# Experts' outputs and feed-forward output in token layout with one residual for both, on eight cores

## The chip, the cores and the metric

The kernel runs on all 8 cores of one Trainium2 chip. Each core computes 256 of the 2048 tokens, with no exchange between the cores. The time is device microseconds (us) of the slowest core, the median of several runs. A core has five engines with instruction streams of their own: PE (TensorE), DVE (VectorE), ACT (ScalarE), POOL (GpSimd) and SP, which here only issues transfers. They meet through semaphores. Matrix products read the on-chip memory (SBUF) and write the accumulators (PSUM); DVE and ACT read both, and POOL works here on SBUF alone.

## What is computed

With `x` of 2048 tokens by 128 channels:

```python
xn = _layernorm(x)
x = x + attn(xn) + moe(xn)

# attn(xn): a block with its own residual
x1  = xn + (flat * gate) @ out_w + out_b        # windowed attention, 16 heads of 8
xn2 = layernorm(x1) * ln2_g + ln2_b
attn = x1 + gelu(xn2 @ fc1_w + fc1_b) @ fc2_w + fc2_b

# moe(xn): 8 experts, weights w[t, e] of the two best, zero elsewhere
act = (clip(up) + 1) * glu(gate)                # per expert, 128 inner channels
moe = sum_e w[t, e] * (act_e @ down_proj_e + down_bias_e)
```

Each query attends to the offsets 0 to 32 and 48, 64, 96, 128, 192 back; a core therefore also reads the 256 tokens ahead of its own. The result is the sum of `x`, `x1`, the feed-forward output with its bias, and the experts' sum.

## The kernel before

Everything is in float32 and written by hand per engine: the order of the lines in a block is the order in which that engine issues them, and every wait is explicit. Nothing loops over tiles of data; a core's 256 tokens are two tiles of 128 (`OWN_TILES`), and all weights are resident.

The first part (to about 29 us) is the layer norm, queries, keys and values, the near scores (33 offsets, four banks), the far scores, the router, and the experts' first product (`experts_in`, L829). `late_consts` (`cl`) is one transfer of constants, and `xt` is another that brings the core's own `x` with channels on the partitions. POOL, after it has ranked the router's values (L277 to L281), adds `xt` and `xn_t` into `base` (L285), then adds the output bias to `xn` (`xn_b`, L287).

The second part is the one that the change rewrites. The order of the engines there:

- DVE: divides the heads' outputs, multiplies experts 0 and 1 by their gates (`times_gate`, L580, on `th` and `up`, both in SBUF), mixes the heads (`mix_t`, L690), clips expert 4 (`clip`, L570), gates experts 2, 3, 4; then `x1` (L698, from PSUM and `xn_b`), its statistics (L702, L705), `clip(5)`, `clip(6)`, the reciprocal (L710), `times_gate(5)`, `z2` of both tiles (L714), `times_gate(6)`, half of `h2_t` (L718), `clip(7)`, `times_gate(7)`, and at the end the sum (L725) and the two output adds (L730).
- POOL: `times_weight(e)` for the experts 0 to 7 in a row (L315), `act_w = th * w_rep`, each as soon as DVE has gated that expert.
- PE: the product of the mixed heads and `out_w` with tokens on the partitions (L915, for `x1`), the same product again with channels on the partitions, accumulated into the experts' sum (L918), `experts_out(0)` to `(4)` (L842), the transposes of `z2` (L924), `experts_out(5)`, the first feed-forward product (L932), `experts_out(6)` and `(7)`, the second feed-forward product (L941).
- ACT: `up`, `th`, the square root, the other half of `h2_t` (L461), and the four GELUs (L465).

Before the change, the experts' sum in bank `B_ACC` has channels on the partitions and 256 tokens in the free dimension: `down_sb[:, e, :]` is the stationary operand and `act_w[:, e, :]` the moving one. A float32 product is two matmul instructions, each with a weight load of its own.

Of the kernel before, what the change touches and what calls it, by code (L numbers as in the profile page):

```python
# [5 lines left out]
CORES = 8  # L6
TOKENS, D = 2048, 128
OWN = TOKENS // CORES
HALO = 256
COLS = HALO + OWN  # L10
TILES, OWN_TILES = COLS // 128, OWN // 128
# [18 lines left out]
FF, EXPERTS, INNER = 512, 8, 128  # L30
# [15 lines left out]
C_G1, C_B1, C_G2, C_B2, C_BQ, C_BK, C_BV, C_BG, C_OB, C_F2B = range(10)  # L46
# [11 lines left out]
C_OBR = C_FAR + OWN_TILES * NFAR * HEADS  # L58
N_L = C_OBR + D


def build(nc, x_own, x_halo, xt, first_consts, w_first, w_gate, late_consts, router, gate_up, down, down_bias, fc1, fc2, out_w, out, w_rows):
    fp32 = mybir.dt.float32
    ALU, ACT, AX = mybir.AluOpType, mybir.ActivationFunctionType, mybir.AxisListType

    with ExitStack() as ctx:
        def sb(name, shape, dt=fp32):
            return ctx.enter_context(nc.sbuf_tensor(name, shape, dt))
# [5 lines left out]
        xo = sb("xo", [128, OWN_TILES * D + 128])  # L74
        xh = sb("xh", [128, (TILES - OWN_TILES) * D])
        xt_sb = sb("xt_sb", [128, OWN])
        ca = sb("ca", [128, N_A])
# [3 lines left out]
        cl = sb("cl", [128, N_L])  # L81
        wr = sb("wr", [128, EXPERTS])
        gu = sb("gu", [128, EXPERTS, 2 * INNER])
        down_sb = sb("down_sb", [128, EXPERTS, D])
        db = sb("db", [EXPERTS, D])
        fc1_sb = sb("fc1_sb", [128, FF])
        fc2_sb = sb("fc2_sb", [128, FC, D])
        outw = sb("outw", [128, D])
        ident = xo[:, X_ID:X_ID + 128]
        cb = wa[:, 3 * D:]  # L90
        wg, q_row, kv_row = wgr[:, 0:D], wgr[:, D:2 * D], wgr[:, 2 * D:4 * D]


        out_bias = sb("out_bias", [128, 1])
        warm = sb("warm", [128, 512], mybir.dt.bfloat16)
# [16 lines left out]
        xn_t = sb("xn_t", [128, OWN])  # L112
        base = sb("base", [128, OWN])
        kbd = sb("kbd", [128, HG, BLOCK + OWN])
# [23 lines left out]
        mix_t = sb("mix_t", [128, OWN])  # L138
# [18 lines left out]
        hid = sb("hid", [128, FC, OWN])  # L157
        y_t = sb("y_t", [128, OWN])

        ps = ctx.enter_context(nc.psum_tensor("ps", [128, 8 * 512], fp32))  # L160

        def bank(b, c0=0, c1=512):
            return ps[:, 512 * b + c0:512 * b + c1]
# [11 lines left out]

        names = ("xo_in xh_in wa_in wg_in cl_in warm_done opened band_done kbd_dve kbd_act ca_in wr_in gu_in0 gu_in1 down_in db_in fc1_in fc2_in outw_in xt_in stored "
                 "dve_chain pool_chain consts_done row_zero kbd_zero zeroed stats_done aggr_done "
# [4 lines left out]
                 "h2_b fc1_ps hid_done fc2_ps outs_ps sum_done y_done w_tr wt_done w_stored wrep_in0 wrep_in1 gu_ps u_done th_done "  # L182
                 "u_clip u_clip_pool gu_act act_done base_done xnb_done").split()
        S = {n: sem(n) for n in names}

        with nc.Block() as block:

            @block.sync
            def _(sp):
                half = EXPERTS // 2  # L190
                sp.dma_start(xo[:], x_own).then_inc(S["xo_in"], 16)
                sp.dma_start(wa[:], w_first).then_inc(S["wa_in"], 16)
                sp.dma_start(ca[:], first_consts).then_inc(S["ca_in"], 16)
                sp.dma_start(wgr[:, 0:3 * D], w_gate).then_inc(S["wg_in"], 16)
                sp.dma_start(wr[:], router).then_inc(S["wr_in"], 16)
                sp.dma_start(cl[:], late_consts).then_inc(S["cl_in"], 16)
                sp.dma_start(gu[:, 0:half, :], gate_up[:, 0:half, :]).then_inc(S["gu_in0"], 16)
                sp.dma_start(xt_sb[:], xt).then_inc(S["xt_in"], 16)
                sp.dma_start(gu[:, half:, :], gate_up[:, half:, :]).then_inc(S["gu_in1"], 16)


                sp.wait_ge(S["far_ev"], 2)
                tiles = kvf[:].rearrange("p s k n -> p s (k n)")
                for d, first, n in SHIFTS:
                    k, start = 4 * ((HALO - d) // 128), (HALO - d) % 128
                    to = slice(first, first + 4 * n - 3, 4)
                    sp.dma_start(tiles[0:128 - start, to], tiles[start:128, k:k + 4 * n - 3:4]
                                 ).then_inc(S["far_shift"], 16)
                    sp.dma_start(tiles[128 - start:128, to], tiles[0:start, k + 4:k + 4 * n + 1:4]
                                 ).then_inc(S["far_shift"], 16)  # L210


                sp.dma_start(down_sb[:], down).then_inc(S["down_in"], 16)
                sp.dma_start(db[:], down_bias).then_inc(S["db_in"], 16)
                sp.dma_start(outw[:], out_w).then_inc(S["outw_in"], 16)
                sp.dma_start(fc1_sb[:], fc1).then_inc(S["fc1_in"], 16)
                sp.wait_ge(S["wt_done"], 1)
                sp.dma_start(w_rows, w_t[:]).then_inc(S["w_stored"], 16)
                sp.wait_ge(S["w_stored"], 16)
                for n, experts in enumerate((slice(0, half), slice(half, EXPERTS))):  # L220
                    rows = w_rows[experts].rearrange("e n -> (e n)").unsqueeze(0).to_broadcast([128, half * OWN])
                    sp.dma_start(w_rep[:, experts].rearrange("p e n -> p (e n)"), rows).then_inc(S[f"wrep_in{n}"], 16)


                sp.dma_start(fc2_sb[:], fc2).then_inc(S["fc2_in"], 16)
                sp.wait_ge(S["y_done"], 2)
                sp.dma_start(out[:, 128:], y_t[:, 128:]).then_inc(S["stored"], 16)
                sp.wait_ge(S["stored"], 16 * 2)

            @block.gpsimd  # L230
            def _(pool):
# [26 lines left out]
                gub = cb[:, C_GU:C_GU + 2 * EXPERTS].rearrange("p (e h) -> p h e", h=2)  # L258
                P.tensor_tensor(out_bias[:], cb[:, C_OB:C_OB + 1], cb[:, C_F2B:C_F2B + 1], ALU.add)
                P.tensor_scalar(up_bias[:], gub[:, 1, :], 1.0, None, ALU.add).then_inc(S["consts_done"], 1)  # L260
                link(P.memset(vbd[:], 0.0))
                for j in range(J):
                    last = P.memset(vbd[32 * j:32 * j + 32, :, :, BLOCK + j], 1.0)
                    if j < J - 1:
# [17 lines left out]
                                ).then_inc(S["rank_done"], 1)  # L282
                pool.wait_ge(S["xt_in"], 16)
                pool.wait_ge(S["xnt_done"], 1)
                P.tensor_tensor(base[:], xt_sb[:], xn_t[:], ALU.add).then_inc(S["base_done"], 1)  # L285
                pool.wait_ge(S["xn_done"], OWN_TILES)
# [49 lines left out]
                far_values(0)  # L336
                for e in range(EXPERTS):
                    times_weight(e)

            @block.scalar  # L340
            def _(act):
# [125 lines left out]
                act.wait_ge(S["y_done"], 1)  # L467
                A.dma_start(out[:, 0:128], y_t[:, 0:128]).then_inc(S["stored"], 16)

            @block.vector  # L470
            def _(dve):
# [241 lines left out]
                for t in range(OWN_TILES):  # L713
# [8 lines left out]

                dve.wait_ge(S["base_done"], 1)
                dve.wait_ge(S["outs_ps"], 1)
                V.scalar_tensor_tensor(out=base[:], in0=bank(B_ACC, 0, OWN), scalar=out_bias[:], in1=base[:], op0=ALU.add,  # L725
                                       op1=ALU.add).then_inc(S["sum_done"], 1)
                dve.wait_ge(S["sum_done"], 1)
                for t in range(OWN_TILES):
                    dve.wait_ge(S["fc2_ps"], t + 1)
                    V.tensor_tensor(y_t[:, 128 * t:128 * t + 128], bank(B_FC2[t], 0, 128), base[:, 128 * t:128 * t + 128],  # L730
                                    ALU.add).then_inc(S["y_done"], 1)

            @block.tensor
            def _(pe):
# [98 lines left out]
                def open_sum():  # L833

                    pe.wait_ge(S["wt_done"], 1)
                    pe.wait_ge(S["db_in"], 16)
                    pe.wait_ge(S["down_in"], 16)
                    E.matmul(bank(B_ACC, 0, OWN), db[:], w_t[:], start=True, stop=False, skip_group_check=True)

                def experts_out(e):  # L840
                    pe.wait_ge(S["act_done"], e + 1)
                    return E.matmul(bank(B_ACC, 0, OWN), down_sb[:, e, :], act_w[:, e, :], start=False,  # L842
                                    stop=(e == EXPERTS - 1), skip_group_check=True)

# [72 lines left out]
                last.then_inc(S["attn_ps"], 1)  # L917
                E.matmul(bank(B_ACC, 0, OWN), outw[:], mix_t[:], start=False, stop=False, skip_group_check=True)  # L918
                for e in range(5):
# [18 lines left out]
                for t in range(OWN_TILES):  # L938
                    for f in range(FC):
                        pe.wait_ge(S["hid_done"], f + 1)  # L940
                        last = E.matmul(bank(B_FC2[t], 0, 128), fc2_sb[:, f, :], hid[:, f, 128 * t:128 * t + 128],  # L941
                                        start=(f == 0), stop=(f == FC - 1))
                    last.then_inc(S["fc2_ps"], 1)
# [82 lines left out]
```

## Time and profile before

| what | value |
|---|---|
| median of 3 runs (lowest to highest) | 46.06 us (45.98 to 48.19) |
| the profiled execution | 46.14 us |
| its span, slowest core (core 4) | 44.4 us |
| spans of the eight cores | 43.6 to 44.4 us |
| granted TensorE clock | 0.999 to 1.000 on every core |
| busy on core 4: PE, DVE, ACT, POOL | 36.0, 32.9, 27.2, 25.7 us |
| shares of the chain of waits: DVE, PE | 50%, 20% |

The span runs from a core's first to its last instruction; the 1.7 us between it and the profiled time lie around it. Busy shares are means over the whole span and don't say what bounds a stage: for that one reads the chain of waits, which follows the last instruction back to whatever released each step, and then the timeline of one engine in the stage in question. In a timeline row the first number is the start and the second the length, both in us; where a row stands for several instructions ("x2"), the length is from the start of the first to the end of the last. What stands in brackets is the idle time ahead of it and what ended it.

### The profile page before, as it was taken

What the parts mean: (1) busy time and instruction counts of PE and PEld (TensorE: products, weight loads), DVE (VectorE), ACT (ScalarE), POOL (GpSimd) and SP (SyncE); (2) the same over time, 40 slices, a digit from 0 to 9 for tenths busy, and PEclk for the clock granted to TensorE, in tenths of its full rate; (3) what the DMA queues carried; (4) which work ended last, traced back from release to release, by engine and by line L of the source; (5) the groups of instructions that cost most, each with busy time, mean ns of one, the idle gap of its engine ahead of it and who ended that gap; (6) DMA issues with size and microseconds to landing.
All of it is one profiled execution on the core that took longest, in us unless ns stands there. A gap on an engine that the chain in (4) does not pass through costs nothing.

```text
span 44.4 us, 1033 instructions; the slowest of 8 cores (43.6 to 44.4 us)
## 1 busy us (share of the span) xinstructions
PE 36.0 (81%) x360; PEld 25.1 (57%) x360; DVE 32.9 (74%) x92; ACT 27.2 (61%) x59; POOL 25.7 (58%) x46
## 2 busy tenths in 40 slices
PE   0999749999997899779999956949988928999800
PEld 0331135698885869378699626617944224889700
DVE  2000995979969899999999799999999998304310
ACT  0930218979859697972960799995892864690000
POOL 5700058987006799999999299816799266510000
PEclk9999999999999999999999999999999999999999
DMA  0299797699806988968710788841000000000021
GB/s 0 66 268 214 225 239 148 155 182 267 360 30 143 269 237 208 78 89 304 254 46 17 288 270 259 163 144 52 15 0 0 7 0 0 15 0 0 0 65 54
DMA packets 3622, 5.69 MB, mean 128 GB/s; under 512 B 528, under 2 KB 2592, under 8 KB 3616
## 3 DMA queue, kind: packets, MB, share of 16 engines
q1 hardware_dynamic: 3328, 5.42, 47.5%
q10 hardware_dynamic: 288, 0.20, 1.8%
q8 instruction: 3, 0.05, 0.7%
q14 instruction: 3, 0.02, 0.2%
HBM read 4.55 MB, written 0.14 MB: 106 GB/s over the span
## 4 chain that ended last, share of the span: by engine, by line
DVE 50%; PE 20%; issue 9%; DMA 8%; POOL 4%; ACT 3%; POOLq 0%; DVEq 0%
DMA xo<-in_x_own 8%; PE ps L932 4%; DVE prob_t L565 4%; PE ps L941 4%; DVE sfar L624 4%; DVE th L580 3%; PE ps L842 3%; DVE nmax L554 3%; DVE ofar L662 3%; DVE kvf L543 2%; DVE kbd L537 2%; PE ps L752 2%; DVE z L714 2%; PE ps L829 2%; DVE prod L642 2%
## 5 line engine op out<-in xcount | busy, mean ns | idle before, releaser
L829 PE MATMUL ps<-xn_t,gu 128*128 128x256 f32 x32 | 8.1, 391 | 0.8 <-ACT th L410 0.8
L315 POOL TENSOR_TENSOR act_w<-th,w_rep 128x256 f32<-128x256 f32 x8 | 6.2, 786 | 3.7 <-DVE th L580 3.7
L829 PEld LDWEIGHTS ps<-xn_t,gu 128*128 128x128 f32 x32 | 5.7, 189 | 1.9 <-issue 1.2
L739 PE MATMUL ps<-warm 128*128 128x512 bf16 x12 | 4.7, 533 | 1.2 <-DVE warm L483 1.2
L842 PE MATMUL ps<-act_w,down_sb 128*128 128x256 f32 x16 | 4.7, 399 | 0.3 <-POOL act_w L315 0.2
L795 PE MATMUL ps<-kbd,qm 128*128 128x256 f32 x16 | 3.9, 388 | 0.4 <-ACT ps L360 0.4
L416 ACT ACTIVATE up<-ps,up_bias 128x256 f32<-128x256 f32 x8 | 3.8, 486 | 0.7 <-PE ps L829 0.7
L580 DVE SCALAR_TENSOR_TENSOR th<-th,up 128x256 f32<-128x256 f32 x8 | 4.1, 545 | 0.1
L410 ACT ACTIVATE th<-ps,wa 128x256 f32<-128x256 f32 x8 | 3.7, 494 | 0.0
L842 PEld LDWEIGHTS ps<-act_w,down_sb 128*128 128x128 f32 x16 | 2.7, 189 | 1.7 <-POOL act_w L315 1.5
L405 ACT ACTIVATE prob<-prob 128x512 f32<-128x512 f32 x4 | 2.5, 631 | 1.8 <-DVE prob L559 1.7
L739 PEld LDWEIGHTS ps<-warm 128*128 128x128 bf16 x12 | 1.4, 128 | 3.7 <-issue 1.6
L795 PEld LDWEIGHTS ps<-kbd,qm 128*128 128x128 f32 x16 | 2.9, 189 | 1.0 <-ACT qm L389 0.6
L297 POOL TENSOR_TENSOR prod<-q_tok,kvf 128x640 f32<-128x640 f32 x2 | 3.1, 1557 | 0.1
L870 PE MATMUL ps<-vbd,prob_t 128*32 128x36 f32 x128 | 2.5, 200 | 0.6 <-ACT vbd L424 0.6
L870 PEld LDWEIGHTS ps<-vbd,prob_t 128*32 128x32 f32 x128 | 2.2, 112 | 1.3 <-ACT vbd L424 0.9
L495 DVE BATCH_NORM_STATS2 stats<-xo 128x6 f32<-128x128 f32 x2 | 0.5, 284 | 3.3 <-DMA xo<-in_x_own 3.3
L565 DVE STREAM_TRANSPOSE prob_t<-prob 128x512 f32<-128x512 f32 x4 | 2.8, 694 | 0.0
L559 DVE TENSOR_TENSOR prob<-ps,nmax 128x512 f32<-128x512 f32 x4 | 2.7, 673 | 0.0
L554 DVE TENSOR_REDUCE nmax<-ps 128x8 f32<-128x512 f32 x4 | 2.7, 668 | 0.0
L303 POOL TENSOR_TENSOR prod<-expo,kvf 128x640 f32<-128x640 f32 x1 | 1.9, 1865 | 0.9 <-ACT expo L448 0.9
L570 DVE TENSOR_SCALAR up<-up 128x256 f32<-128x256 f32 x6 | 2.4, 405 | 0.0
(138 smaller groups left out, 82.3 us busy)
## 6 DMA issues: line engine op xcount, KB each, us to landing
gu<-in_gate_up SPq DMA_DIRECT2D x2, 512.0 KB, 8.1
w_rep<-w_rows SPq DMA_DIRECT2D x2, 512.0 KB, 5.8
kvf<-kvf SPq DMA_DIRECT2D x3, 192.0 KB, 3.0
down_sb<-in_down SPq DMA_DIRECT2D x1, 512.0 KB, 6.8
fc_sb<-in_fc SPq DMA_DIRECT2D x2, 256.0 KB, 6.8
ca<-in_first_consts SPq DMA_DIRECT2D x1, 256.0 KB, 5.0
wa<-in_w_first SPq DMA_DIRECT2D x1, 211.0 KB, 4.3
cl<-in_late_consts SPq DMA_DIRECT2D x1, 196.0 KB, 6.1
```

Source lines behind the costliest of these rows:

```text
L297: P.tensor_tensor(heads_prod[:, t], q_tok[:, t, :].rearrange("p (h d) -> p h d", d=HD).unsqueeze(1).to_broadcast([128, NFAR, HEADS, HD]), ...
L315: P.tensor_tensor(act_w[:, e, :], th[:, e, :], w_rep[:, e, :], ALU.mult).then_inc(S["act_done"], 1)
L410: A.activation(th[:, e, :], bank(B_GU[e % len(B_GU)], 0, OWN), ACT.Gelu_apprx_sigmoid, bias=col(C_GU + 2 * e)).then_inc(S["th_done"], 1)
L416: A.activation(up[:, e, :], bank(B_GU[e % len(B_GU)], OWN, 2 * OWN), ACT.Identity, bias=up_bias[:, e:e + 1]).then_inc(S["u_done"], 1)
L554: V.tensor_reduce(nmax[:, SC_BLOCKS * b:SC_BLOCKS * b + SC_BLOCKS, :], sc[b], AX.X, ALU.max, negate=True).then_inc(S["near_max"], 1)
L565: V.transpose(prob_t[:, SC_BLOCKS * b:SC_BLOCKS * b + SC_BLOCKS].rearrange("p s g w -> p (s g w)"), prob[:, b, :]).then_inc(S["probt_done" ...
L580: V.scalar_tensor_tensor(out=th[:, e, :], in0=th[:, e, :], scalar=TOP, in1=up[:, e, :], op0=ALU.min, op1=ALU.mult).then_inc(S["gu_act"], 1)
L739: last = E.matmul(bank(b), warm[:, 0:128], warm[:], start=True, stop=True, skip_group_check=True)
L795: last = E.matmul(sc[b][:, i].rearrange("p g w -> p (g w)"), qm[:, s].rearrange("p j r -> p (j r)"), kbd[:, :, BLOCK * s:BLOCK * s + WINDO ...
L829: last = E.matmul(bank(B_GU[e % len(B_GU)], OWN * half, OWN * half + OWN), gu[:, e, INNER * half:INNER * half + INNER], xn_t[:], start=Tru ...
L842: return E.matmul(bank(B_ACC, 0, OWN), down_sb[:, e, :], act_w[:, e, :], start=False, stop=(e == EXPERTS - 1), skip_group_check=True)
L870: last = E.matmul(O_NEAR[32 * g:32 * g + 32, t, VB * hg:VB * hg + VB], prob_t[:, s, hg, BLOCK * half:BLOCK * half + BLOCK], vbd[:, s + hal ...
```

## The change

The experts' sum and the second feed-forward product get tokens on the partitions: the stationary and the moving operand change places, so each becomes one product per tile of 128 tokens. The product of mixed heads and `out_w` into the experts' sum (L918) goes; in its place the residual takes `x1` itself, which already holds `xn`, the attention output and its bias. POOL forms `xf = x + fc2_b` early, where `base` was formed, and, between `times_weight(4)` and `times_weight(5)`, `rest = x1 + xf`. DVE adds the experts' sum to `rest` at the end. The transfer `xt` goes, the constants `cl` get 128 more columns (the bias of the second feed-forward product in rows), the small add `out_bias` (L259) goes, and the output is stored with tokens in rows, so that each half is one contiguous piece.

```diff
-                sp.dma_start(xt_sb[:], xt).then_inc(S["xt_in"], 16)
...
-                sp.dma_start(out[:, 128:], y_t[:, 128:]).then_inc(S["stored"], 16)
+                sp.dma_start(out[128:, :], y_t[:, 1, :]).then_inc(S["stored"], 16)
...
-                P.tensor_tensor(out_bias[:], cb[:, C_OB:C_OB + 1], cb[:, C_F2B:C_F2B + 1], ALU.add)
...
-                pool.wait_ge(S["xt_in"], 16)
-                pool.wait_ge(S["xnt_done"], 1)
-                P.tensor_tensor(base[:], xt_sb[:], xn_t[:], ALU.add).then_inc(S["base_done"], 1)
+                P.tensor_tensor(xf[:], xo[:, 0:OWN_TILES * D].rearrange("p (t n) -> p t n", t=OWN_TILES),
+                                cl[:, C_F2R:C_F2R + D].unsqueeze(1).to_broadcast([128, OWN_TILES, D]), ALU.add
+                                ).then_inc(S["xf_done"], 1)
...
-                for e in range(EXPERTS):
+                for e in range(5):
+                    times_weight(e)
+                pool.wait_ge(S["xf_done"], 1)
+                pool.wait_ge(S["x1_read"], 1)
+                P.tensor_tensor(rest[:], x1[:], xf[:], ALU.add).then_inc(S["rest_done"], 1)
+                for e in range(5, EXPERTS):
                     times_weight(e)
...
-                A.dma_start(out[:, 0:128], y_t[:, 0:128]).then_inc(S["stored"], 16)
+                A.dma_start(out[0:128, :], y_t[:, 0, :]).then_inc(S["stored"], 16)
...
-                dve.wait_ge(S["base_done"], 1)
+                dve.wait_ge(S["rest_done"], 1)
                 dve.wait_ge(S["outs_ps"], 1)
-                V.scalar_tensor_tensor(out=base[:], in0=bank(B_ACC, 0, OWN), scalar=out_bias[:], in1=base[:], op0=ALU.add,
-                                       op1=ALU.add).then_inc(S["sum_done"], 1)
+                V.tensor_tensor(rest[:], bank(B_ACC, 0, OWN_TILES * D).rearrange("p (t c) -> p t c", c=D), rest[:], ALU.add
+                                ).then_inc(S["sum_done"], 1)
...
-                    V.tensor_tensor(y_t[:, 128 * t:128 * t + 128], bank(B_FC2[t], 0, 128), base[:, 128 * t:128 * t + 128],
-                                    ALU.add).then_inc(S["y_done"], 1)
+                    V.tensor_tensor(y_t[:, t, :], bank(B_FC2[t], 0, D), rest[:, t, :], ALU.add
+                                    ).then_inc(S["y_done"], 1)
...
-                    E.matmul(bank(B_ACC, 0, OWN), db[:], w_t[:], start=True, stop=False, skip_group_check=True)
+                    for t in range(OWN_TILES):
+                        E.matmul(bank(B_ACC, D * t, D * t + D), w_t[:, 128 * t:128 * t + 128], db[:], start=(t == 0),
+                                 stop=False, skip_group_check=True)
...
-                    return E.matmul(bank(B_ACC, 0, OWN), down_sb[:, e, :], act_w[:, e, :], start=False,
-                                    stop=(e == EXPERTS - 1), skip_group_check=True)
+                    for t in range(OWN_TILES):
+                        last = E.matmul(bank(B_ACC, D * t, D * t + D), act_w[:, e, 128 * t:128 * t + 128], down_sb[:, e, :],
+                                 start=False, stop=False, skip_group_check=True)
+                    return last
...
-                E.matmul(bank(B_ACC, 0, OWN), outw[:], mix_t[:], start=False, stop=False, skip_group_check=True)
...
-                        last = E.matmul(bank(B_FC2[t], 0, 128), fc2_sb[:, f, :], hid[:, f, 128 * t:128 * t + 128],
+                        last = E.matmul(bank(B_FC2[t], 0, D), hid[:, f, 128 * t:128 * t + 128], fc2_sb[:, f, :],
                                         start=(f == 0), stop=(f == FC - 1))
...
-                               (far if core else far_start).reshape(128, -1), rows(a["L0_attn_out_b"])], axis=1)
+                               (far if core else far_start).reshape(128, -1), rows(a["L0_attn_out_b"]), rows(a["L0_attn_fc2_b"])], axis=1)
...
-    return np.concatenate([r.results[c]["y"].T for c in range(CORES)]).reshape(1, TOKENS, D)
+    return np.concatenate([r.results[c]["y"] for c in range(CORES)]).reshape(1, TOKENS, D)
```

## Rows read from the trace of the kernel before

**Rows 1.** Chain of waits, core 4, its last 12 us (start us, length us, what)

```profile
32.09 1.27 DVE th L580 x2
...
36.36 0.44 PE ps L924 x2
36.80 0.43 PE ps L842 x2
...
37.40 1.97 PE ps L932 x8
39.36 0.86 PE ps L842 x4
40.22 1.80 PE ps L941 x16
```

**Rows 2.** Timeline of POOL, single instructions of the weighting

```profile
31.12 0.77 POOL L315 TENSOR_TENSOR act_w<-th,w_rep 128x256 f32<-128x256 f32 x1
...
33.92 0.72 POOL L315 TENSOR_TENSOR act_w<-th,w_rep 128x256 f32<-128x256 f32 x1
...
35.46 0.76 POOL L315 TENSOR_TENSOR act_w<-th,w_rep 128x256 f32<-128x256 f32 x1 [0.82 <-DVE th L580]
...
36.72 0.72 POOL L315 TENSOR_TENSOR act_w<-th,w_rep 128x256 f32<-128x256 f32 x1 [0.50 <-DVE th L580]
```

**Rows 3.** Timeline of DVE, the same operations with POOL idle and busy

```profile
24.57 0.29 DVE L570 TENSOR_SCALAR up<-up 128x256 f32<-128x256 f32 x1
...
29.81 0.42 DVE L580 SCALAR_TENSOR_TENSOR th<-th,up 128x256 f32<-128x256 f32 x1
...
30.88 0.43 DVE L570 TENSOR_SCALAR up<-up 128x256 f32<-128x256 f32 x1
...
31.23 0.94 DVE L580 SCALAR_TENSOR_TENSOR th<-th,up 128x256 f32<-128x256 f32 x1
...
33.29 0.41 DVE L698 TENSOR_TENSOR x<-ps,xn_b 128x256 f32<-128x256 f32 x1
...
34.43 0.56 DVE L570 TENSOR_SCALAR up<-up 128x256 f32<-128x256 f32 x2
...
34.99 0.40 DVE L580 SCALAR_TENSOR_TENSOR th<-th,up 128x256 f32<-128x256 f32 x1
...
35.56 0.74 DVE L714 TENSOR_SCALAR z<-x,mv,rs 128x128 f32<-128x128 f32 x1
...
37.06 0.54 DVE L570 TENSOR_SCALAR up<-up 128x256 f32<-128x256 f32 x1
```

**Rows 4.** Timeline of PE, single stretches

```profile
26.99 1.97 PE L829 MATMUL ps<-xn_t,gu 128*128 128x256 f32 x8 [0.83 <-ACT th L410]
...
31.56 0.60 PE L918 MATMUL ps<-mix_t,outw 128*128 128x256 f32 x2
...
40.06 1.95 PE L941 MATMUL ps<-hid,fc_sb 128*128 128x128 f32 x16
```

**Rows 5.** Groups by line: weight loads of the experts' second product (busy us, mean ns)

```profile
L842 PEld LDWEIGHTS ps<-act_w,down_sb 128*128 128x128 f32 x16 | 2.7, 189 | 1.7 <-POOL act_w L315 1.5
```

**Rows 6.** Timeline of all engines, the issue of `cl` and the router

```profile
3.06 0.43 SPq L196 DMA_DIRECT2D cl<-in_late_consts  x1
...
12.05 0.17 DVE L586 TENSOR_TENSOR logit<-ps,cl 128x16 f32<-128x16 f32 x1
...
15.53 0.73 POOL L285 TENSOR_TENSOR base<-xt_sb,xn_t 128x256 f32<-128x256 f32 x1
15.61 0.69 DVE L606 SCALAR_TENSOR_TENSOR rank<-rank,logit 128x16 f32<-128x16 f32 x1 [0.28 <-POOL rank L281]
...
16.22 0.74 POOL L287 TENSOR_TENSOR xn_b<-xn,cl 128x256 f32<-128x256 f32 x1
```

**Rows 7.** Transfers: KB, us from issue to landing

```profile
cl<-in_late_consts SPq DMA_DIRECT2D x1, 196.0 KB, 6.1
...
y<-y_t SPq DMA_DIRECT2D x1, 64.0 KB, 1.6
```

More of the change, by code:

```diff
@@ L58, with build @@
 C_OBR = C_FAR + OWN_TILES * NFAR * HEADS
-N_L = C_OBR + D
-def build(nc, x_own, x_halo, xt, first_consts, w_first, w_gate, late_consts, router, gate_up, down, down_bias, fc1, fc2, out_w, out, w_rows):
+C_F2R = C_OBR + D
+N_L = C_F2R + D
+def build(nc, x_own, x_halo, first_consts, w_first, w_gate, late_consts, router, gate_up, down, down_bias, fc1, fc2, out_w, out, w_rows):
     fp32 = mybir.dt.float32
@@ L75, in build @@
         xh = sb("xh", [128, (TILES - OWN_TILES) * D])
-        xt_sb = sb("xt_sb", [128, OWN])
         ca = sb("ca", [128, N_A])
@@ L91, in build @@
         wg, q_row, kv_row = wgr[:, 0:D], wgr[:, D:2 * D], wgr[:, 2 * D:4 * D]
-        out_bias = sb("out_bias", [128, 1])
         warm = sb("warm", [128, 512], mybir.dt.bfloat16)
@@ L112, in build @@
         xn_t = sb("xn_t", [128, OWN])
-        base = sb("base", [128, OWN])
+        xf = sb("xf", [128, OWN_TILES, D])
+        rest = sb("rest", [128, OWN_TILES, D])
         kbd = sb("kbd", [128, HG, BLOCK + OWN])
@@ L157, in build @@
         hid = sb("hid", [128, FC, OWN])
-        y_t = sb("y_t", [128, OWN])
+        y_t = sb("y_t", [128, OWN_TILES, D])
         ps = ctx.enter_context(nc.psum_tensor("ps", [128, 8 * 512], fp32))
@@ L174, in build @@
         N_TOK = bank(B_NTOK, 0, OWN_TILES * HEADS).rearrange("p (t n) -> p t n", t=OWN_TILES)
-        names = ("xo_in xh_in wa_in wg_in cl_in warm_done opened band_done kbd_dve kbd_act ca_in wr_in gu_in0 gu_in1 down_in db_in fc1_in fc2_in outw_in xt_in stored "
+        names = ("xo_in xh_in wa_in wg_in cl_in warm_done opened band_done kbd_dve kbd_act ca_in wr_in gu_in0 gu_in1 down_in db_in fc1_in fc2_in outw_in stored "
                  "dve_chain pool_chain consts_done row_zero kbd_zero zeroed stats_done aggr_done "
@@ L182, in build @@
                  "h2_b fc1_ps hid_done fc2_ps outs_ps sum_done y_done w_tr wt_done w_stored wrep_in0 wrep_in1 gu_ps u_done th_done "
-                 "u_clip u_clip_pool gu_act act_done base_done xnb_done").split()
+                 "u_clip u_clip_pool gu_act act_done xf_done rest_done xnb_done").split()
         S = {n: sem(n) for n in names}
@@ L1012 @@
         arrays = {"x_own": np.concatenate(tiles, axis=1), "x_halo": np.concatenate([halo[0:128], halo[128:]], axis=1),
-                  "xt": own.T, "first_consts": first_consts(core), "w_first": shared["w_first"],
+                  "first_consts": first_consts(core), "w_first": shared["w_first"],
                   "w_gate": shared["w_gate"], "late_consts": late_consts(core),
@@ L1020 @@
            for k, v in in_maps[0].items()]
-    y = nc.dram_tensor("y", (D, OWN), mybir.dt.float32, kind="ExternalOutput").ap()
+    y = nc.dram_tensor("y", (OWN, D), mybir.dt.float32, kind="ExternalOutput").ap()
     w_rows = nc.dram_tensor("w_rows", (EXPERTS, OWN), mybir.dt.float32, kind="Internal").ap()
```

## The prediction

> **What bounds the kernel now.** I read the chain of waits first, because the change touches little but the last third. From 32 us on it alternates: DVE gates the experts 3 and 4, forms `x1` and its statistics, clips, and normalises `z2`; from the transposes of `z2` (36.36 us) to the end it is PE without a pause worth naming: two transposes, expert 5, eight matmuls of the first feed-forward product, four of experts 6 and 7, sixteen of the second product [rows 1]. So before 36.3 us a microsecond counts if it lies on DVE, after it if it lies on PE. POOL is on neither stretch, and has a hole of 0.82 us ahead of `act_w(5)`, which is where the new add is put [rows 2].
>
> Then I read POOL's and DVE's timelines against each other, because POOL's adds and DVE's operations lie side by side there. The same clip takes 0.29 us with POOL idle and 0.54 us beside an `act_w`; the same gating takes 0.42 and 0.94 [rows 3]. The ends tell why: `act_w(1)` runs from 31.12 to 31.89, and the gating that started at 31.23 ends at 32.17, 0.28 after it; `act_w(6)` ends at 37.44, and the clip that started at 37.06 ends at 37.60, 0.16 after it; `act_w(5)` ends at 36.22, and the second `z2` at 36.30 [rows 2, 3]. A DVE operation that takes all its tensors from SBUF is held until POOL's two-input operation is over. `x1`, which reads PSUM, is not: 0.41 us with POOL busy [rows 3]. POOL's operation is hardly lengthened by it, at 0.72 to 0.77 [rows 2].
>
> **The change part by part.**
>
> *The new add on POOL (`rest`).* Its waits cost nothing: `x1` is there at 33.70, and POOL comes to it when `act_w(4)` ends, at 34.64 [rows 2, 3]. Behind it are queued `act_w(5)` to `(7)`. For its length I take 0.77, that of `act_w(1)`, since the sequence there is the same: an `act_w` right ahead of it (0.03 us overlapped) and a clip of DVE waiting at the boundary [rows 2, 3]. So it runs from 34.61 to 35.38. There the clip that was waiting at the boundary (30.88 to 31.31) got through, and the next DVE operation was held. The same here: `clip(5)`, started at 34.43, passes; `clip(6)` is held to 35.38 and ends 0.16 later, at 35.54. Now both clips are through at 34.99 [rows 3]. That is 0.55 us later. Reciprocal, gating of expert 5, `act_w(5)` and `z2` follow each other as now (POOL can't start `act_w(5)` ahead of that gating), so `z2`, the transposes and all of PE behind them move by 0.55.
>
> The bounds: if both clips pass and only the gating of expert 5 is held, it ends 0.28 after the add, at 35.66 in place of 35.39 (34.99 and 0.40 [rows 3]): 0.27 us. If the add is granted only when `clip(5)` is through, about 0.16 after `act_w(4)`, at 34.80, it ends 0.72 later, at 35.52, and `clip(6)` at 35.68: 0.69 us. I take 0.55, which rests on the boundary at 31.12 to 31.31, where POOL's add was not put back.
>
> The Trainium skill ("SBUF — State Buffer", section "Who interferes with whom") states that GpSimd shares a port pair with VectorE, and that a VectorE instruction with two SBUF inputs, or one in a two-port mode, and a GpSimd instruction that reads SBUF shut each other out for the whole instruction, the first to start having it. That speaks against an add placed in POOL's hole, as the rows do; by "the first to start", `clip(5)` (waiting since 34.43) would come ahead of the add, which is the 0.69 above, so the total would be 46.06 + 0.69 + 0.04 = 46.79. The boundary at 31.12 does not show POOL put back so far, so I stay with the row.
>
> *Experts' outputs.* Per expert four matmuls of 128 columns for two of 256. Of 256 columns four take 0.86 in the chain, of 128 columns sixteen take 1.80, 0.1125 each, with a weight load each [rows 1]. For experts 6 and 7, on the path: 8 x 0.1125 = 0.90 against 0.86, +0.04. By the row's own length (1.95 / 16 = 0.122 [rows 4]) it would be 0.98, +0.12; by equal columns per time, 0. Expert 5 adds 0.02, hidden: PE stands from 37.23 to 37.40 waiting for `h2_t` [rows 1]; without that cover it costs 0.02. Experts 0 to 4 are fed by POOL at one per 0.75 us or more and need 0.45 each.
>
> *The second product of the mixed heads (L918)* gives PE 0.43 to 0.60 us back at 31.56 [rows 4]. Nothing of it reaches the end: the product that `x1` waits for is ahead of it, `x1` starts at 33.29 behind DVE's gatings [rows 1, 3], and what follows on PE waits for POOL's `act_w`. I count 0.
>
> *The second feed-forward product* keeps its 16 matmuls of 128 columns with 16 loads: 0. Its stationary operand is now `hid`, but the wait for `hid` stood ahead of load and matmul before too. *The last sum* reads PSUM and one tensor and ends well ahead of the first output tile. *The opening product* with the down bias becomes four for two, ahead of a wait of PE for ACT of 0.83 us [rows 4]: 0, and 4 x 0.1225 - 2 x 0.215 = 0.06 without that cover.
>
> *POOL's early add (`xf`).* The same shape as `xn_b`, which also repeats a row of constants: 0.74 against the 0.73 of `base` [rows 6]. `base` already holds the rank on DVE, 0.69 us for 16 elements, and `xf` stands at the same place: 0.01, taken as 0. The bound on the other side is 0 as well, since `xf` can't start before the ranks are out. The small `out_bias` gone ahead of it moves only work that then waits for the router.
>
> *Transfers.* `xt` goes with its issue on SP, so the second half of `gate_up` starts about one issue (0.43 us [rows 6]) earlier; `cl` grows by 64 KB to 260 KB. It takes 6.1 us now for 196 KB from an issue at 3.06 [rows 6, 7]; by its own mean rate 64 KB are 2.0 us at the very most, a landing at 11.2, and its first reader that counts is the router's sum on DVE at 12.05 [rows 6]. Take 0. The stores keep 64 KB in 512-byte pieces, now one contiguous block: 1.6 us now [rows 7]. The trace of before shows no contiguous store; I take 0 and give it 0.2 either way, since it is the same size from the same queue.
>
> **Sum.** 0.55 + 0.04 = 0.59. The profiled execution goes from 46.14 to 46.73 (span 44.4 to 45.0); it lies 0.08 above the median, so the median goes from 46.06 to 46.65 us, 1.3% slower. That is within 2%, about what a measurement of this kernel can tell from no change.
>
> **The rivals.**
>
> *The hole takes the add.* POOL's 0.82 us hole [rows 2] is as long as the add; if DVE is not held by it, or POOL does all the yielding, the only cost left is PE's: 46.06 + 0.04 = 46.10, not slower to speak of. For it: the hole is there on the row. Against: every `act_w` beside which DVE had a pure SBUF operation held it [rows 2, 3]. It decides at 34.64: whether `clip(6)` ends by 35.0.
>
> *Weight loads bind.* The loads of L842 are recorded at 189 ns [rows 5]. If, with new weights for every 128 columns, that is the pace, experts 6 and 7 take 8 x 0.189 = 1.51, +0.65, and expert 5 4 x 0.189 = 0.76, of which 0.33 - 0.17 = 0.16 shows. With the hold: 46.06 + 0.55 + 0.65 + 0.16 = 47.42, over 2% slower. Against it stands the second feed-forward product, which runs at 0.1125 per pair of load and matmul on the same shape [rows 1]. It decides from a load pace above 0.1125.
>
> *The early end gives something back.* A store that lands 0.2 sooner, with the least hold: 46.06 + 0.27 + 0 - 0.2 = 46.13. I count it into the first case's range.
>
> **How the numbers follow.** The hold as worked out has 0.7: 46.65, its own range 46.13 (least hold, faster store) to 46.87 (0.69 and 0.12). The hole that takes the add 0.12: 46.10. Loads that bind 0.08: 47.42. The remaining 0.10 is for what the trace does not show, on both sides, more of it above. The range from 46.05 to 46.90 covers the first two cases and leaves out about 2 in 10. Slower by over 2% (above 46.98): the loads' 0.08 and 0.07 of the rest. Faster by over 2%: 0.02, as nothing on the path is removed. Within: 0.83.
>
> **What the profile would show.** If right: `rest` on POOL from the end of `act_w(4)`, 0.7 to 0.8 us long, without idle ahead of it; one of the two clips at some 0.8 us, ending about 0.16 after `rest`; gating, `act_w(5)` and `z2` in the same spacing, later by 0.4 to 0.7; the matmuls of experts 6 and 7 at 0.11 us each; the front of the chain unchanged to 34.4 us. Wrong would be: clips of 0.28 us beside `rest`; matmuls of the experts at 0.19; `cl` as what DVE waits for ahead of the router's sum; a granted clock under the 1.000 of now in the stretch where PE now stands longer; or an output transfer far from 1.6 us.

## The result and the profile after

The changed kernel takes 48.02 us, median of 4 runs, against 46.11 for the kernel before: a ratio of 1.0386, 95% interval 1.0276 to 1.0496. It is slower by three times what was forecast, and outside the range.

The profiled execution took 47.96 us. The cores come first; each row is a span and the mean granted TensorE clock, here of a core of usual length, the next longest, and the slowest.

```profile
core 0: 44.1 us, clock 1.000
core 1: 44.8 us, clock 1.000
...
core 7: 46.2 us, clock 0.963
```

Seven cores lie at 44.1 to 44.8 us, where before had 43.6 to 44.4: half a microsecond more, about what the sum had said. The eighth has a clock of 0.963 and sets the time. It is not one bad core: in the four executions a core with a mean clock under 0.97 occurred each time, seven times in 32, on cores 2, 5, 6 and 7, while the median span of the others was 44.4 us. (Executions with such a core occur for the kernel before too, 2 of 13 beside the first experiments, and ratios leave disturbed runs out; so the share of executions with such a core is given below beside the ratio.)

The chain of waits of core 7, over the stretch of [rows 1]:

```profile
32.97 0.35 DVE x L701
...
34.11 0.34 DVE up L573 x2
34.46 0.60 issue
35.05 0.15 DVE rs L713
...
36.51 0.44 PE ps L930 x2
36.94 0.45 PE ps L848 x4
37.39 0.15 issue
37.54 3.18 PE ps L938 x8
40.72 1.35 PE ps L848 x8
42.07 1.80 PE ps L947 x16
```

Two rows differ much from before: the "issue" ahead of the reciprocal, 0.60 us where the chain before has

```profile
34.85 0.06 issue
```

and the first feed-forward product, 3.18 us in place of 1.97 for the same eight matmuls. (In "issue" the engine waits for nothing that the profile shows.) The timeline of POOL, DVE and PE on the same core explains the first:

```profile
34.03 1.10 DVE L573 TENSOR_SCALAR up<-up 128x256 f32<-128x256 f32 x2
...
34.21 0.77 POOL L339 TENSOR_TENSOR rest<-x,xf 128x256 f32<-128x256 f32 x1
...
34.32 0.81 DVE L573 TENSOR_SCALAR up<-up 128x256 f32<-128x256 f32 x1
...
35.60 0.76 POOL L313 TENSOR_TENSOR act_w<-th,w_rep 128x256 f32<-128x256 f32 x1 [0.63 <-DVE th L583]
...
36.51 0.44 PE L930 MATMUL ps<-xo,z 128*128 128x128 f32 x2 [1.50 <-DVE z L717]
```

The two clips take 1.10 us for 0.56 [rows 3], the second of them 0.81 by itself; they end at 35.13, 0.15 after the add. PE, whose work ahead of the transposes still ends 0.97 us after the clips begin, now stands 1.50 us. In the kernel before the same row of PE's timeline (core 4) has 0.97:

```profile
36.36 0.44 PE L924 MATMUL ps<-xo,z 128*128 128x128 f32 x2 [0.97 <-DVE z L714]
```

The granted clock by stretch (us; busy us and count of PE, PE's loads, DVE, ACT, POOL; then PEclk, the granted clock as a share of 2.4 GHz, the transfers' share and GB/s) explains the second:

```profile
34.00:36.50 2.50, 1.01 (x7) 0.65 (x6) 2.50 (x9) 1.69 (x3) 1.74 (x3) 1.00 0.04 10
...
37.40:38.00 0.60, 0.46 (x2) 0.47 (x3) 0.49 (x2) 0.04 (x1) 0.18 (x1) 1.00 0.00 0
38.00:39.00 1.00, 1.00 (x4) 0.80 (x4) 0.26 (x1) 0.48 (x1) 0.66 (x1) 0.57 0.00 0
39.00:40.00 1.00, 1.00 (x4) 0.82 (x3) 0.00 (x0) 0.57 (x2) 0.07 (x1) 0.50 0.00 0
...
41.50:42.00 0.50, 0.50 (x6) 0.50 (x5) 0.00 (x0) 0.00 (x0) 0.00 (x0) 0.95 0.00 0
```

From about 38 to 41.5 us PE runs at 0.50, the 1.2 GHz level, though it is busy all through; on this core it fell after the stand, not in it. On core 1, whose clock stayed, the same products take what they took before:

```profile
37.80 1.96 PE L938 MATMUL ps<-h_t,fc_sb 128*128 128x256 f32 x8
...
39.60 1.05 PE L848 MATMUL ps<-down_sb,act_w 128*128 128x128 f32 x8
...
40.49 1.95 PE L947 MATMUL ps<-fc_sb,hid 128*128 128x128 f32 x16
```

On core 7 the fall costs 3.18 - 1.97 = 1.21 in the first feed-forward product and 1.35 - 0.90 = 0.45 in the outputs of experts 6 and 7. Of these 1.66 us, 1.4 reach the time: the next longest core stands at 44.8.

How much of the change is not the clock's is read from the clips on, by the last output add, here of core 1 and of core 4 before:

```profile
42.48 0.29 DVE L733 TENSOR_TENSOR y_t<-ps,rest 128x128 f32<-128x128 f32 x1 [0.53 <-PE ps L947]
```

```profile
42.05 0.29 DVE L730 TENSOR_TENSOR y_t<-ps,base 128x128 f32<-128x128 f32 x1 [0.53 <-PE ps L941]
```

From the start of the two clips (34.28 on core 1, 34.43 before) to the end of this add it is 8.49 us, for 7.91 before. Read in the same way on every core, the trace of before has 7.91 or 7.92 on all eight, the changed kernel 8.47 to 8.49 on the seven whose clock stayed, and 10.15 on core 7. So the forecast of 0.59 is met with 0.57 on seven cores, and the clock adds 1.67 on the eighth.

The front is as forecast, and no store is faster: `xf` takes 0.73 where `base` took 0.73 [rows 6], `cl` lands 5.6 us after its issue, and the stores 1.6:

```profile
15.14 0.73 POOL L281 TENSOR_TENSOR xf<-xo,cl 128x256 f32<-128x256 f32 x1
```

```profile
cl<-in_late_consts SPq DMA_DIRECT2D x1, 260.0 KB, 5.6
...
y<-y_t SPq DMA_DIRECT2D x1, 64.0 KB, 1.6
```

### The profile page after: what moved, and what is told of

The parts are those of the page before. It is cut to its first block, busy times and chain, and to the rows that moved or that the text cites. A ratio compares the mean times of both kernels' runs of the same rounds, so it can differ in the third digit from the quotient of the medians.

```text
span 46.2 us, 1064 instructions; the slowest of 8 cores (44.1 to 46.2 us)
## 1 busy us (share of the span) xinstructions
PE 37.0 (80%) x376; PEld 27.6 (60%) x376; DVE 33.4 (72%) x92; ACT 27.4 (59%) x59; POOL 26.2 (57%) x46
## 3 DMA queue, kind: packets, MB, share of 16 engines
q1 hardware_dynamic: 3184, 5.35, 45.3%
## 4 chain that ended last, share of the span: by engine, by line
DVE 48%; PE 23%; issue 9%; DMA 7%; POOL 4%; ACT 3%; POOLq 0%; DVEq 0%
DMA xo<-in_x_own 7%; PE ps L938 7%; DVE prob_t L568 4%; PE ps L947 4%; PE ps L848 4%; DVE sfar L627 4%; DVE th L583 3%; DVE nmax L557 3%; DVE ofar L665 3%; DVE kvf L546 2%; DVE kbd L540 2%; PE ps L755 2%; DVE z L717 2%; PE ps L832 2%; DVE prob L562 2%
## 5 line engine op out<-in xcount | busy, mean ns | idle before, releaser
L848 PE MATMUL ps<-down_sb,act_w 128*128 128x128 f32 x32 | 5.4, 307 | 0.6 <-POOL act_w L313 0.6
L848 PEld LDWEIGHTS ps<-down_sb,act_w 128*128 128x128 f32 x32 | 4.8, 216 | 1.4 <-POOL act_w L313 1.2
L938 PE MATMUL ps<-h_t,fc_sb 128*128 128x256 f32 x8 | 3.2, 568 | 0.1
L468 ACT ACTIVATE hid<-ps,wa 128x256 f32<-128x256 f32 x4 | 1.9, 477 | 1.9 <-PE ps L938 1.9
L573 DVE TENSOR_SCALAR up<-up 128x256 f32<-128x256 f32 x6 | 2.9, 497 | 0.0
```

Source lines behind the costliest of these rows:

```text
L848: last = E.matmul(bank(B_ACC, D * t, D * t + D), act_w[:, e, 128 * t:128 * t + 128], down_sb[:, e, :], start=False, stop=False, skip_group ...
L938: E.matmul(bank(B_FC1[f], 0, OWN), fc1_sb[:, 128 * f:128 * f + 128], h2_t[:], start=True, stop=True).then_inc(S["fc1_ps"], 1)
```

## The experiments

Theory A: the add on POOL holds a clip of DVE for 0.55 us; that delays `z2`, so PE stands longer, and on some cores its granted clock then falls in the products behind. Rivals: the token layout, with twice the matmuls and loads in the experts' outputs, draws the clock down or costs by itself (B); the new transfers and the early add cost (C).

**The add behind the last weighting.** Everything of the change stays but the place of the add.

```diff
-                for e in range(5):
+                for e in range(EXPERTS):
                     times_weight(e)
                 pool.wait_ge(S["xf_done"], 1)
                 pool.wait_ge(S["x1_read"], 1)
                 P.tensor_tensor(rest[:], x1[:], xf[:], ALU.add).then_inc(S["rest_done"], 1)
-                for e in range(5, EXPERTS):
-                    times_weight(e)
```

> The changed kernel with the add of the residual on POOL moved behind the last of the experts' weightings. Theory A (the add holds DVE's clip, so PE stands longer ahead of the transposes of z2, 1.50 us in place of 0.97, and on some core the granted clock then falls from 2.4 to 1.2 GHz inside the feed-forward product): the two clips together take 0.56 us again and not 1.10, PE stands 0.97 us, the clock stays at 1.000 on all cores, time 46.0 to 46.3 us, ratio 0.995 to 1.005. Theory B (the token layout itself, with twice the matmuls and weight loads, draws the clock down or costs by itself): still 47.5 us or more with a core under 0.97. Theory C (it is the new transfers and the early add): unchanged at 47.5 to 48.

Measured: 46.37 us (46.0 to 46.3 expected), median of 10, beside 46.33 for the kernel before; ratio 1.000, interval 0.996 to 1.004. A core under 0.97 in 2 of 10 executions, beside before's 2 of 13. Two more, at 47.34 and 47.38 us, have every clock at 1.000 and a long core 5 (45.5 and 45.6 us); what made them long is not shown, but the clock is not the only thing that does. Its timeline on the slowest core:

```profile
34.41 0.57 DVE L571 TENSOR_SCALAR up<-up 128x256 f32<-128x256 f32 x2
...
36.34 0.44 PE L928 MATMUL ps<-xo,z 128*128 128x128 f32 x2 [0.96 <-DVE z L715]
...
38.86 0.73 POOL L339 TENSOR_TENSOR rest<-x,xf 128x256 f32<-128x256 f32 x1
...
40.34 0.43 DVE L726 TENSOR_TENSOR rest<-ps,rest 128x256 f32<-128x256 f32 x1 [2.24 <-PE ps L846]
```

The clips are back at 0.57 and PE's stand at 0.96. The add runs at 38.86 to 39.59, in a stretch in which DVE does nothing, and is there 0.75 us ahead of the sum that needs it. From the clips to the last output add all eight cores take 7.94 or 7.95 us, 0.03 more than before, which is what the rest of the change costs in this stretch; the other 0.54 of the 0.57 was the add's place. B and C fall: layout, transfers, early add and the dropped product come to nothing together, to within the 0.4% of the interval.

**Filling PE's stand.** The add stays where the change put it. `zeros(n, b)` issues `n` matmuls of 512 columns on a tile of zeros into accumulator bank `b`; nobody reads what they write.

```diff
                 for e in range(5):
                     experts_out(e)
+                zeros(5, 5)
```

> The changed kernel with five matmuls on zeros (512 columns each, 0.21 us) behind the fifth expert's output on PE, so that PE stands some 0.4 us in place of 1.50; the add stays where it is. Theory A: the hold of DVE stays (clips 1.10 us together) but the clock does not fall: 1.000 on all cores, 46.5 to 46.8 us, ratio 1.010 to 1.016. Theory B (more matmuls and loads draw the clock down): the same fall or a worse one, 47.5 us or more. Theory D (the hold costs nothing by itself, all is the clock): 46.1.

Measured: 46.87 (46.5 to 46.8 expected), median of 4, ratio 1.0138, interval 1.0049 to 1.0227; 46.66 in the profiled execution, no core under 0.97 in three of four.

```profile
34.43 1.10 DVE L573 TENSOR_SCALAR up<-up 128x256 f32<-128x256 f32 x2
...
34.61 0.77 POOL L339 TENSOR_TENSOR rest<-x,xf 128x256 f32<-128x256 f32 x1
...
36.91 0.44 PE L931 MATMUL ps<-xo,z 128*128 128x128 f32 x2 [0.41 <-DVE z L717]
...
37.94 1.96 PE L939 MATMUL ps<-h_t,fc_sb 128*128 128x256 f32 x8
```

The hold is all there (1.10), PE stands 0.41 us, and the feed-forward product takes 1.96. So useless matmuls make the changed kernel faster by the difference of the two ratios, 0.025 or 1.1 us (the two intervals don't meet), and what is left, 0.0138 or 0.64 us, is the hold with the layout: it does cost, so theory D of the expectation falls too. The prediction said 0.59; by the interval of the ratio the cost lies between 0.2 and 1.0 us. The traces are the better measure of its size: 0.54 on the clips, and 8.47 to 8.49 us on all eight cores from the clips to the last output add, as on the seven cores of the changed kernel. One of the four executions, at 49.71, still has two cores under 0.97.

**The add alone, in the kernel before.** The result of this add is read by nobody.

```diff
-                for e in range(EXPERTS):
+                for e in range(5):
+                    times_weight(e)
+                pool.wait_ge(S["x1_read"], 1)
+                P.tensor_tensor(extra[:], x1[:], xn_b[:], ALU.add)
+                for e in range(5, EXPERTS):
                     times_weight(e)
```

> The kernel before with one operation more: POOL adds x1 and xn_b into a tile that nobody reads, at the place where the change puts its add; all layouts are the old ones. Theory A: clips 1.10 us together, PE stands 1.50 us ahead of the transposes, a core or two per execution with a clock near 0.963 and a span of 45.5 to 46.3, time 47.3 to 48.1, ratio 1.03 to 1.045. Theory B (the layout is the cause): at most 46.7, all clocks at 1.000.

Measured: 48.18, median of 5 (47.17 to 48.23), beside 46.33; no ratio was formed for this run. In four of the five a core lay under 0.97, 15 of 40 cores in all and up to five at once where one or two were expected, at 47.82 to 48.23 us; the profiled execution is the fifth, at 47.17, with every clock at 1.000:

```profile
34.94 1.10 DVE L575 TENSOR_SCALAR up<-up 128x256 f32<-128x256 f32 x2
...
35.11 0.77 POOL L341 TENSOR_TENSOR extra<-x,xn_b 128x256 f32<-128x256 f32 x1
...
37.40 0.44 PE L929 MATMUL ps<-xo,z 128*128 128x128 f32 x2 [1.50 <-DVE z L719]
```

The same hold and the same stand of 1.50 us, with all layouts old, on six of the eight cores (on the other two POOL's weightings come later and PE stands less). That the clock fell after it is seen in the other four executions, by their clocks alone. (This core is late by some 0.5 us from its first transfer on, which is why 47.17 lies above the 46.7 of the hold alone.)

**PE stands without any hold.** One product of PE is moved, nothing is added.

```diff
-                for e in range(5):
+                for e in range(4):
                     experts_out(e)
...
+                experts_out(4)
                 experts_out(5)
```

> The kernel before with the output product of expert 4 on PE put behind the transposes of z2, beside that of expert 5; no operation more or less. PE then stands from about 34.4 to 36.36, near 1.9 us, with DVE and POOL as before, and 0.43 us of matmuls come onto the path, of which 0.17 is hidden. Theory A (it is PE's standing that the clock answers to, whatever the cause): +0.26 where the clock stays, and some 1.2 to 1.7 us more on a core where it falls, so 47.4 to 48.2 us, with a core under 0.97 in most executions. If the clock has nothing to do with PE's standing: 46.3 to 46.4 and 1.000 everywhere.

Measured: 47.66, median of 4, ratio 1.0277, interval 1.0197 to 1.0357; a core under 0.97 in all four executions, 12 of 32 cores. The slowest core:

```profile
34.23 0.57 DVE L570 TENSOR_SCALAR up<-up 128x256 f32<-128x256 f32 x2
...
36.17 0.44 PE L924 MATMUL ps<-xo,z 128*128 128x128 f32 x2 [1.66 <-DVE z L714]
...
37.75 3.14 PE L933 MATMUL ps<-h_t,fc_sb 128*128 128x256 f32 x8
```

The clips are not held, PE stands 1.66 us, and the feed-forward product takes 3.14. The 12 cores include an execution in which the four cores of one die lay at 0.853 to 0.944 together; without it they are 8 of 24. The 0.26 us that moving the product was expected to cost is not there: cores whose clock stayed take 7.94 or 7.95 us from the clips to the last output add, for 7.91, and have a median span of 43.95, for 44.1 in the kernel before beside it. The two fallen cores take 9.56 and 9.63. So the loss is the clock's, and it is PE's standing that the clock answers to, whatever made PE stand.

**An earlier `x1`.** Built on the late add: `x1` ahead of the gating of expert 4, `z2` ahead of the gatings of 4 and 5 and of `clip(6)`, the outputs of experts 4 to 7 behind the first feed-forward product.

```diff
                 times_gate(3)
-                times_gate(4)
...
                 clip(5)
-                clip(6)
...
-                times_gate(5)
                 dve.wait_ge(S["rs2_done"], 1)
...
-                times_gate(6)
+                times_gate(4)
                 dve.wait_ge(S["z2_tr"], 1)
...
+                clip(6)
+                times_gate(5)
+                times_gate(6)
                 clip(7)
```

> A version meant to beat both: the token layout with the add of the residual behind the last weighting (as in the run of the late residual), and on DVE x1 moved ahead of the gating of expert 4, z2 ahead of the gatings of experts 4 and 5 and of clip 6; on PE the outputs of experts 4 to 7 all behind the first feed-forward product. Theory A (the last third is a chain of DVE, then PE; what stands ahead of z2 on DVE moves the end): x1 some 0.85 us earlier, z2 at about 34.7 in place of 36.3, the first feed-forward product at about 35.9; PE then carries two more experts behind it, and the weighting of expert 7 ends at about 39.5, so the end moves by only 0.2 to 0.6 us: 45.5 to 45.9, if PE's stand stays short enough for a clock of 1.000. Rival: the chain of gatings and weightings on DVE and POOL takes over as the bound and the time is 46.0 to 46.6.

Measured: 46.56 (45.5 to 45.9 expected), median of 12, ratio 0.9965, interval 0.9905 to 1.0026: no difference that can be told. Cores whose clock stayed have a median span of 43.5 us, where the kernel before, run beside it, has 43.9; but in 9 of 12 executions a core lay under 0.97. Its trace, on a core with a clock of 1.000:

```profile
34.22 0.60 DVE L712 TENSOR_SCALAR z<-x,mv,rs 128x128 f32<-128x128 f32 x2
...
34.88 0.44 PE L928 MATMUL ps<-xo,z 128*128 128x128 f32 x2 [0.23 <-DVE z L712]
...
35.95 1.97 PE L935 MATMUL ps<-h_t,fc_sb 128*128 128x256 f32 x8 [0.63 <-DVE h_t L716]
...
37.75 2.20 PE L846 MATMUL ps<-down_sb,act_w 128*128 128x128 f32 x16
```

The feed-forward product starts 1.4 us sooner, PE then carries two more experts, and 0.4 is left at the end. Some of the 1.4 goes to the two experts, 0.89 by 0.111 us a matmul. Some more is waiting: the sixteen matmuls of the experts take 2.20 us, where the 1.05 of eight and eight more at 0.111 would be 1.94, and the loads of the last four wait for POOL's last weighting. So the rival, that the weightings take over, holds for some 0.25 us (an estimate from these rows). The time of 46.56, inside the rival's range, is the fallen cores': their spans are 44.4 us and up. PE's stand is now in pieces, 0.23 and 0.63 us, with 0.49 ahead of expert 2.

**The late add with fillers.** Three matmuls on zeros behind expert 4's output, on the first experiment's kernel.

```diff
                 for e in range(5):
                     experts_out(e)
+                zeros(3, 5)
```

> The changed kernel with the add behind the last weighting, and three matmuls on zeros behind the fifth expert's output, so that PE stands some 0.3 us in place of 0.97. Theory A: the median stays at 46.1 to 46.3, the ratio at 0.995 to 1.005, and the executions at 47 us and above, of which the run without fillers had several, become fewer. Rival (those executions have another cause): as many as without fillers.

Measured: 46.37, median of 12, ratio 1.003, interval 0.9991 to 1.0069; a core under 0.97 in 1 of 12 against 2 of 10 without fillers. Two counts as small as these don't tell the theories apart; that the fillers cost nothing is all it shows.

**The earlier `x1` with fillers.** Built on the run before the last.

```diff
+                zeros(2, 5)
                 experts_out(2)
                 experts_out(3)
+                zeros(1, 5)
...
                     E.transpose(bank(B_Z2[t], 0, 128), z2[:, t, :], ident).then_inc(S["z2_tr"], 1)
+                zeros(2, 2)
```

> The version with the early x1, with matmuls on zeros (512 columns, 0.21 us each) where its trace shows PE standing: two behind the output of expert 1 (0.49 us), one behind that of expert 3 (0.23 us), two behind the transposes of z2 (0.63 us). Theory A (the version without them was 0.5 us shorter on every core whose clock stayed, and lost that on the cores whose clock fell after these stands): all clocks at 1.000 in most executions, 45.4 to 45.8 us, ratio 0.985 to 0.995. Rival (the fall has another cause, or the fillers take more than the stands): 46 us or more, with a core near 0.962.

Measured: 46.08 (45.4 to 45.8 expected), median of 12, beside 46.29; ratio 0.9965, interval 0.992 to 1.0011. A core under 0.97 in 2 of 12 executions, not 9, and 2 of 17 for the kernel before beside it: the fillers keep the clock. The ratio is that of the version without fillers; the median of all executions went from 0.37 us above the kernel before (46.56 and 46.19) to 0.21 below it. All spans of the profiled execution lie at 43.0 to 43.8 us. The gain expected (0.985 to 0.995) is missed by a little, and the version cannot be told from the kernel before; it is some 4% faster than the changed one (0.9965 / 1.0386 = 0.96).

## Why the prediction was wrong, point by point

- *The hold of DVE by the add on POOL.* Right in place and size. The add ran 0.77 us from the end of `act_w(4)`, one clip passed and the other was held, and the clips took 1.10 for 0.56, 0.54 more, where 0.55 was said. The Trainium skill ("SBUF — State Buffer", section "Who interferes with whom") has GpSimd and such VectorE instructions as the prediction names shut each other out of a shared port pair, whoever issues first having it for the whole instruction. The trace agrees with the shutting out, by the clip of 0.81 us; by "first" the hold would have been 0.69, and there the measurement decides: the add was not put back behind the waiting clip (34.21 to 34.98 in the changed kernel's trace).
- *"So `z2`, the transposes and all of PE behind them move by 0.55."* This step failed: it has PE's work only shift, at an unchanged pace. It did so on the cores whose clock stayed, by 0.57 with the layout. But on one core or more in each execution the matmuls behind also slowed: the longer stand of PE, 1.50 us for 0.97, is followed by a granted clock of 0.50 from about 38 to 41.5 us on core 7, which costs it 1.67 us; in the three shorter executions the fallen cores' spans are 45.3 to 46.3, 0.9 to 1.9 above the 44.4 of the others. The text named a lower clock "in the stretch where PE now stands longer" as something that would make it wrong, but gave it no price, no chance of its own and no term in the sum; on core 7 it came behind that stretch. With eight cores and the slowest counting, a fall on one core in eight is enough: 7 of 32 cores fell, in 4 of 4 executions. Filling the stand took the fall away in three of four executions (ratio 1.0138), lengthening it without a hold brought it (1.0277).
- *Experts' outputs, +0.04.* Right: eight matmuls from 39.60 to 40.49 on core 1, 0.111 us each, and 0.03 in all by the run with the late add. The rival that weight loads bind is refuted by the same row.
- *The hole that takes the add.* Refuted by the clips: `clip(6)` ended 1.10 us after `clip(5)` began, not 0.56. The right place for the add was the other hole, behind `act_w(7)`, where DVE has nothing to do.
- *L918, the feed-forward layout, `xf`, `cl`, the stores at nothing.* Shown together by the ratio of 1.000 with the late add, to within 0.4%; that two of them cancel each other was not tried. The rival's store that lands 0.2 sooner isn't there: 1.6 us, as before.
- *The range* had its upper end at the hold's own bounds, 46.90. The median without the fall, 46.87, lies inside; the time with it does not.

The Trainium skill ("TensorE: Matmul & The Clock Gate", section "Part 1: The HAM clock gate") has the throttled clock as the default, released by activity. The traces agree with that in so far as 0.50 followed the longer stands and came back to 1.00 during dense work.

## What to carry to other kernels

A delay on one engine has two prices: its own length, and what the engine that waits for it does afterwards; where TensorE is made to stand longer ahead of its densest stretch, the sum needs a case with that stretch at half clock, weighted by the number of cores, of which the slowest counts. An idle hole on GpSimd is not free for a tensor add while VectorE works from SBUF (0.54 us here); put it where VectorE is idle, as the late add was, or reads PSUM, as `x1` did in 0.41 us with GpSimd busy [rows 3]. A filler of useless matmuls shows whether a loss is the clock's, as five of them did here.

## What the runs showed of the hardware

Between a stand of 0.97 us and one of 1.50 the share of cores that fell went from 12 of 424 (the kernel before, in all executions beside the experiments; four of the 12 are one die's cores together in one execution) to 7 of 32 (the changed kernel) and 15 of 40 (the add alone); with 1.66 it was 12 of 32. One long stand is not needed: pieces of 0.49, 0.23 and 0.63 us were followed by a fall on 15 of 96. Cores with the same program and the same stands part ways: in the profiled execution of the changed kernel PE stood 1.49 or 1.50 us on all eight, and one fell. What decides between them was not tried.

Nor does the fall come at one place in the work. Each row (columns as above) is of the 0.2 us in which it came, on core 7 of the changed kernel, and on cores 4 and 3 of the kernel with the moved product:

```profile
38.00:38.20 0.20, 0.20 (x2) 0.17 (x2) 0.20 (x1) 0.00 (x0) 0.00 (x0) 0.84 0.00 0
```

```profile
36.80:37.00 0.20, 0.20 (x3) 0.15 (x2) 0.20 (x2) 0.20 (x1) 0.20 (x1) 0.61 0.00 0
```

```profile
35.40:35.60 0.20, 0.00 (x0) 0.00 (x1) 0.20 (x2) 0.10 (x1) 0.06 (x1) 0.76 0.00 0
```

The transposes that end the stand start at 36.51, 36.17 and 35.60 there: the fall came some 1.6 and 0.7 us into the work behind, and on core 3 just ahead of it, with PE still standing. So the stretch that runs at half clock is not the stand itself, and which products pay for it differs from core to core.
